# Attention strips of four planes: one transfer per head group for q and k, two for the output

**Profile.** The page is one execution under the profiler, slowest core; times in us unless marked ns, Lnnn a source line. Parts: engine busy times, 40 slices in busy tenths (PEclk is TensorE's granted clock), DMA queues, the critical chain, the costliest instruction groups (busy, mean ns, idle before and its releaser), DMA issues.

```text
span 1473.6 us, 25744 instructions
## 1 busy us (share of the span) xinstructions
PE 1383.0 (94%) x7593; PEld 709.9 (48%) x7593; DVE 1100.6 (75%) x1919; ACT 1004.0 (68%) x1700; POOL 492.0 (33%) x636
## 2 busy tenths in 40 slices
PE   7989999999999999999999999999999999999886
PEld 4444444544445454454545444454544445454375
DVE  4868778687877878697877869787786878777263
ACT  0656678777677777667777777777776777877433
POOL 3112324233443423343341433334233334423133
PEclk9999999999999999999999999999999999999799
DMA  6030302112120311212031221103121120310000
GB/s 137 13 59 16 58 17 47 27 39 39 31 40 16 59 21 42 34 32 38 15 61 19 44 32 36 33 15 61 19 49 29 36 35 12 56 19 24 8 8 15
DMA packets 54486, 51.24 MB, mean 35 GB/s; under 512 B 10264, under 2 KB 36376, under 8 KB 54424
## 3 DMA queue, kind: packets, MB, share of 16 engines
q1 hardware_dynamic: 54432, 50.57, 18.1%
HBM read 11.68 MB, written 4.19 MB: 11 GB/s over the span
## 4 chain that ended last, share of the span: by engine, by line
PE 61%; DVE 20%; ACT 8%; issue 7%; SPq 2%; POOL 1%; DMA 1%; DVEq 0%; ACTq 0%; POOLq 0%
PE fill_ps L488 25%; PE o_ps L629 12%; PE sT_ps L597 10%; DVE maxes L1137 9%; PE s_ps L616 3%; DVE gated L1110 2%; PE fill_ps L504 2%; PE fill_ps L448 2%; ACT acts L816 2%; DVE o_chan L1017 2%; ACT probs L903 2%; PE fill_ps L525 2%; ACT L816 1%; DVE gated L1103 1%; ACT L903 1%
## 5 line engine op out<-in xcount | busy, mean ns | idle before, releaser
L1137 DVE TENSOR_REDUCE maxes<-s_ps 128x2 f32<-128x1024 f32 x506 | 615.1, 1216 | 262.9 <-PE s_ps L616 262.0
L903 ACT ACTIVATE probs<-sT_ps 128x512 f32<-128x512 f32 x1024 | 556.5, 598 | 293.8 <-PE sT_ps L597 291.8
L597 PE MATMUL sT_ps<-q_rows,k_rows 26*128 26x512 f32 x1024 | 276.5, 497 | 13.0 <-ACT probs L903 9.9
L629 PE MATMUL o_ps<-probs,v_cols 128*16 128x512 f32 x2048 | 275.4, 610 | 1.6 <-ACT o_group L811 1.6
L597 PEld LDWEIGHTS sT_ps<-q_rows,k_rows 26*128 26x128 f32 x1024 | 103.1, 182 | 337.1 <-issue 191.6
L616 PE MATMUL s_ps<-k_rows,q_rows 24*128 24x512 f32 x1012 | 253.0, 496 | 11.9 <-DVE maxes L1137 9.5
L488 PE MATMUL fill_ps<-hid_a,h1T 128*128 128x512 f32 x720 | 216.8, 427 | 20.7 <-DVE hid_a L1024 14.1
L488 PE MATMUL fill_ps<-hid_a,h2T 128*128 128x512 f32 x696 | 209.8, 418 | 0.0
L488 PEld LDWEIGHTS fill_ps<-hid_a,h1T 128*128 128x128 f32 x720 | 125.0, 192 | 82.2 <-issue 50.0
L488 PEld LDWEIGHTS fill_ps<-hid_a,h2T 128*128 128x128 f32 x696 | 119.7, 190 | 39.2 <-issue 21.6
L1370 POOL TENSOR_TENSOR hid_a<-acts,hid_a 128x512 fp32r<-128x512 f32 x30 | 43.1, 1457 | 263.8 <-DVE hid_a L1024 259.5
(11 more groups left out here) (205 smaller groups left out, 1749.3 us busy)
## 6 DMA issues: line engine op xcount, KB each, us to landing
q_rows<-q_split SPq DMA_DIRECT2D x256, 48.0 KB
k_rows<-k_split SPq DMA_DIRECT2D x256, 48.0 KB
o_chan<-o_group SPq DMA_DIRECT2D x256, 32.0 KB
x_in<-in_L_attn_x SPq DMA_DIRECT2D x16, 256.0 KB, 2.8
x_res<-in_L_attn_x SPq DMA_DIRECT2D x16, 256.0 KB, 3.2
out_x<-y_out SPq DMA_DIRECT2D x15, 256.0 KB, 3.1
q_rows<-max_rows SPq DMA_DIRECT2D x128, 8.0 KB
gated<-in_L_ffn_h_w SPq DMA_DIRECT2D x1, 1024.0 KB, 8.4
```

Source lines behind the costliest of these rows:

```text
L597: nc.tensor.matmul(sT_ps[:, sT_bank(u), :], k_rows[strip, g, P * kt:P * kt + P], q_rows[strip, g, :], start=True, stop=True).then_inc(sT_d ...
L629: last = nc.tensor.matmul(o_ps[32 * i:32 * i + 2 * D, :], v_cols[:, kt, 4 * g + i, :], probs[:, t % 2, i, :], start=(kt == 0), stop=(kt == 3))
L903: nc.scalar.activation(probs[:, t % 2, i, :], sT_ps[:, sT_bank(u), :], ACT.Exp, scale=SCALE).then_inc(exp_done, 1)
L1137: nc.vector.reduce_max(maxes[:, g % 2, qt, i:i + 2], banks, AX.X).then_inc(max_done, 1)
```

**Starting point.**

| | before |
|---|---|
| median of 3 runs | 1481.59 us (1477.61 to 1482.79) |
| profiled execution: its time, its span | 1475.68 us, 1473.6 us |
| TensorE busy / its weight loads | 94% / 48% of the span |
| VectorE, ScalarE, GpSimd busy | 75%, 68%, 33% |
| DMA: moved, share of the 16 engines | 51.24 MB, 18.1% |
| q_rows<-q_split, k_rows<-k_split | 256 issues each, 48.0 KB |
| o_chan<-o_group | 256 issues, 32.0 KB |
| q_rows<-max_rows | 128 issues, 8.0 KB |
| chain that ended last | TensorE 61%, VectorE 20%, ScalarE 8%, issue 7%, DMA 1% |

**Reference program.**

```python
qkv = (x @ qkv_w + qkv_b).reshape(b, n, 3, H, D)        # H = 16, D = 8
q, k, v = jnp.moveaxis(qkv, 2, 0)
attn = jax.nn.softmax(jnp.einsum('bnhd,bmhd->bhnm', q, k) * scale, axis=-1)
out = jnp.einsum('bhnm,bmhd->bnhd', attn, v).reshape(b, n, c) @ proj_w + proj_b
...
x = x + _layernorm(attention(_layernorm(x)))
h = silu(lin(x, w1) * s1) * (lin(x, w2) * s2)           # 128 -> 512
h = gelu(lin(h, h1)); h = gelu(lin(h, h2))              # 512 -> 512, twice
x = x + _layernorm(lin(h, w3))                          # 512 -> 128
```

**Change tried.** A strip now has 32 rows: four planes for each of 8 channels, channel by channel. q_split and k_split get a fourth plane, set once to zeros and ones. The row maxima overwrite two rows of the fourth plane of q_rows (rows 3 and 7 of a strip) and meet ones there; the other rows of that plane are zero in q_rows. A whole head group of q or of k moves in one transfer of 256 KB. v_cols has four columns per channel (value, one, zero, zero), and the output and its sums move in two transfers with a partition step of four. The transfers that placed the rows of ones and the clearing of o_ps go away, and GpSimd sets the constants.

```diff
-QROWS = 3 * D
+PLANES = 4
...
-        v_cols = sb("v_cols", [P, NT, H, 2 * D])
+        v_cols = sb("v_cols", [P, NT, H, PLANES * D])
...
-        q_split = sb("q_split", [P, 3, N], F32R)
-        k_split = sb("k_split", [P, 3, N], F32R)
+        q_split = sb("q_split", [P, PLANES, N], F32R)
+        k_split = sb("k_split", [P, PLANES, N], F32R)
...
-            sp.wait_ge(consts_pool, 5)
-            for row in range(QROWS, QROWS + MROWS):
-                sp.dma_start(k_rows[row::STRIP, :, :].bitcast(F32), ones_rows).then_inc(ones_placed, 16)
...
                 wait_apart(sp, (q_split_done, j + 1), (sT_done, (j - 1) * 64 + 16 * g + 16))
-                for i in range(4):
-                    h = 4 * g + i
-                    strip = slice(STRIP * i, STRIP * i + QROWS)
-                    sp.dma_start(q_rows[strip, g, :].bitcast(F32), q_split[D * h:D * h + D].bitcast(F32)).then_inc(kq_moved[g], 16)
+                heads = slice(STRIP * g, STRIP * g + STRIP)
+                sp.dma_start(q_rows[:, g, :].bitcast(F32), q_split[heads].bitcast(F32)).then_inc(kq_moved[g], 16)
                 wait_apart(sp, (k_split_done, j + 1))
-                for i in range(4):
-                    h = 4 * g + i
-                    strip = slice(STRIP * i, STRIP * i + QROWS)
-                    sp.dma_start(k_rows[strip, g, :].bitcast(F32), k_split[D * h:D * h + D].bitcast(F32)).then_inc(kq_moved[g], 16)
+                sp.dma_start(k_rows[:, g, :].bitcast(F32), k_split[heads].bitcast(F32)).then_inc(kq_moved[g], 16)
...
-                    sp.dma_start(q_rows[QROWS + m::STRIP, g, :].bitcast(F32),
+                    sp.dma_start(q_rows[PLANES * m + 3::STRIP, g, :].bitcast(F32),
                                  max_rows[4 * m:4 * m + 4, g % 2, :].bitcast(F32)).then_inc(max_moved[g], 16)
...
-                for i in range(4):
-                    h = 4 * g + i
-                    sp.dma_start(o_chan[D * h:D * h + D], o_group[32 * i:32 * i + 2 * D, :]).then_inc(o_moved, 16)
+                for plane in (1, 0):
+                    sp.dma_start(o_chan[STRIP * g:STRIP * g + STRIP, plane, :], o_group[plane::PLANES, :]).then_inc(o_moved, 16)
...
-                strip = slice(STRIP * i, STRIP * i + QROWS + MROWS)
+                strip = slice(STRIP * i, STRIP * i + STRIP)
...
-                    strip = slice(STRIP * i, STRIP * i + QROWS)
+                    strip = slice(STRIP * i, STRIP * i + STRIP)
...
-                    last = nc.tensor.matmul(o_ps[32 * i:32 * i + 2 * D, :], v_cols[:, kt, 4 * g + i, :], probs[:, t % 2, i, :],
+                    last = nc.tensor.matmul(o_ps[STRIP * i:STRIP * i + STRIP, :], v_cols[:, kt, 4 * g + i, :], probs[:, t % 2, i, :],
...
-            nc.vector.memset(o_ps[:], 0.0).then_inc(zeros_dve, 1)
...
-            pool_ops.memset(ones_rows, 1.0).then_inc(consts_pool, 1)
-            pool_ops.memset(v_cols[:, :, :, 1:2 * D:2], 1.0).then_inc(consts_pool, 1)
...
+            pool_ops.memset(q_split[:, 3, :].bitcast(F32), 0.0).then_inc(consts_pool, 1)
+            pool_ops.memset(k_split[:, 3, :].bitcast(F32), 1.0).then_inc(consts_pool, 1)
+            pool_ops.memset(v_cols[:].rearrange("p k h d -> p (k h d)"), 0.0).then_inc(consts_pool, 1)
+            pool.wait_ge(consts_pool, 6)
+            pool_ops.memset(v_cols[:, :, :, 1::PLANES], 1.0).then_inc(consts_pool, 1)
...
-                    last = pool_ops.tensor_tensor(v_cols[:, kt, 4 * g:4 * g + 4, 0:2 * D:2], src, bias, ALU.add)
+                    last = pool_ops.tensor_tensor(v_cols[:, kt, 4 * g:4 * g + 4, 0::PLANES], src, bias, ALU.add)
```

More of the change, by code:

```diff
@@ L146, in build @@
         max_rows = sb("max_rows", [4 * MROWS, 2, N], F32R)
-        ones_rows = probs[0:4, 0, :, :]
-        v_cols = sb("v_cols", [P, NT, H, 2 * D])
+        v_cols = sb("v_cols", [P, NT, H, PLANES * D])
         hid_a = sb("hid_a", [P, 2, HC, N], F32R)
@@ L205, in build @@
         small_loaded = sem("small_loaded")
-        ones_placed = sem("ones_placed")
         consts_pool = sem("consts_pool")
-        zeros_dve = sem("zeros_dve")
         wT_turned = sem("wT_turned")
@@ L317, in wait_apart @@
                 ready.append((q, v))
-            eng.wait_ge(consts_pool, 5)
+            eng.wait_ge(consts_pool, 7)
             for q, v in ready:
@@ L433, in _ @@
         def _(pe):
-            pe.wait_ge(consts_pool, 5)
+            pe.wait_ge(consts_pool, 7)
             pe.wait_ge(w_lo, 1)
@@ L588, in transposed_scores @@
                 if isinstance(b, int) and b == 0 and t == 0 and i == 0:
-                    pe.wait_ge(ones_placed, 16 * MROWS)
-                    pe.wait_ge(zeros_dve, 1)
                     pe.wait_ge(max_done, 2 * LEAD)
@@ L609, in scores @@
                 if qt == 0 and half == 0:
-                    wait(pe, kq_moved[g], 128 * (j + 1))
+                    wait(pe, kq_moved[g], 32 * (j + 1))
                 first = isinstance(b, int) and b == -1
@@ L809, in empty_o @@
                 act.wait_ge(pv_done, 16 * j + 4 * g + 4)
-                wait(act, o_moved, 64 * (4 * j + g))
+                wait(act, o_moved, 32 * (4 * j + g))
                 nc.scalar.activation(o_group[:], o_ps[:], ACT.Identity).then_inc(o_emptied, 1)
@@ L1056, in other @@
                 if 8 <= u < 12 and valid(b - 1):
-                    dve.wait_ge(o_moved, 256 * b)
+                    dve.wait_ge(o_moved, 128 * b)
                     part = slice(P * (u - 8), P * (u - 7))
@@ L1067, in other @@
                     wait_apart(dve, (emptied["act"], fill_count(b, "q", "act")),
-                               *((kq_moved[g], 128 * (b + 1)) for g in range(G)))
+                               *((kq_moved[g], 32 * (b + 1)) for g in range(G)))
                     nc.vector.tensor_copy(q_split[:, 0:2, :], twice(turned)).then_inc(q_hi_done, 1)
@@ L1300, in finish @@
             def finish():
-                dve.wait_ge(o_moved, 64 * 4 * B)
+                dve.wait_ge(o_moved, 32 * 4 * B)
                 z_split_o(0)
```

**After the run.** The kernel now needs 0.7% less time.

Five runs of the changed kernel gave a median of 1466.66 us (1461.77 to 1468.62), five of the kernel before 1477.61 us (1475.42 to 1482.79): ratio 0.993, 95% interval 0.9908 to 0.9953. The kernel became faster by 0.7%. The profiled execution took 1463.63 us with a span of 1461.8 us.

What follows compares the result with a forecast made beforehand. TensorE, busy for 94% of the span, was taken to set the time. From 1481.6 us, minus 1.4 at the end, plus 1 for loads, came about 1481 us; stated 1480.5 us, 8 chances in 10 between 1474 and 1488 us.

Steps and rivals of the forecast that it cites:

- The queue feeds transfers early enough: SyncE queue: six transfers per head group for fourteen free it but move almost nothing on TensorE's path; one 1.5 us wait.
- the steady elements: Steady work: TensorE waits for a DMA only once, 1.5 us; a third more q and k bytes add no wait.
- The end: Tail: four o_chan issues take 2.79 us, TensorE stands 2.67 us for q_split; two issues fewer give back 1.4 us.
- The start: First k issues end at 22.2 us, warm-up products at 25.6 us, so an earlier landing is not used.
- The wider products: Score products: 32 rows cost nothing; value loads of 32 columns take 107 ns, mostly hidden, 0 to 3 us over 2048.
- The rival: Value products go at their loads' pace, each paying 13.4 ns: 27 us, 1509 us; less than one chance in ten.

Runs made afterwards that it cites:

- the one that only starts later: Kernel before with ten more warm-up products ahead of the first scores, steady work some 2.5 us later: median 1473.89 us, ratio 1.0001.
- the wide score rows alone: Kernel before with both score products contracting over 32 rows of each strip (24 and 26 before), q_rows and k_rows cleared once: 1473.57 us, ratio 0.9984.

**Why the prediction was wrong.**

The main cause: the lasting gain is 4.2 us (± 0.5), and it comes from the SyncE queue, above all in the first batch element. The measured medians of five runs each differed by 10.9 us, but both lay off what more runs gave: those of the kernel before 2.6 to 3.7 us above its later medians, those of the changed kernel 2.5 us under its later one, at a higher mean granted clock of TensorE (0.9848 for 0.9819). With twelve runs of the changed kernel against 29 of the kernel before, the medians differed by 4.8 us (ratio 0.9962, interval 0.9942 to 0.9982). The lasting part is read at equal clock, from a line of span against mean granted clock through all 135 runs with one level for each kernel. With all transfers cut into four again and everything else of the change kept, the kernel stood at a span of 1471.8 us at a clock of 0.982, where the changed kernel stood at 1467.1 and the kernel before at 1471.0 to 1471.3.

**"The queue feeds transfers early enough" was the step that failed.** The prediction found one wait of 1.5 us on the maxima's DMA, counted it to the steady work, and took the freeing of the queue for almost nothing. But it was no steady work. In the list of waits of the kernel before another one stood beside it: TensorE for ScalarE's copy to o_group, 1.6 us, also once. In the timeline that copy had itself stood 2.24 us for a DMA, since the output of a head group was queued behind eight moves of q and k, at some 0.7 us of issue each. Both fall in the first batch element, which runs in about 73 us where later ones take 84.5, while the issuing takes as long as ever. Laid side by side, the two traces part there by 3.5 us. The same stretch of work takes 20.3 to 20.5 us in all four kernels that issue q and k in pieces of 24 rows and 16.9 us in all three traces with one transfer each for q and k; with the changed kernel's transfers cut in four it is 19.7 us. A wait on the copy of another engine can be a DMA wait at second hand.

**In the steady elements the forecast was right.** An undisturbed element takes 84.55 us before and 84.58 us after. Freeing the queue is worth nothing there.

**The end was sized right locally.** Two output transfers fewer were forecast to give 1.4 us; TensorE's wait for q_split shrank by 1.8 us. From the last row-maximum reduction to the end, at the same granted clock of 0.90, the kernel before took 122.2 us and the changed kernel 120.4 us in one trace each. With the four output transfers (and the 16-column values) put back it took 121.1 us, although the wait for q_split was back at its old size, and over all runs that kernel was only 0.4 us (± 0.6) slower at equal clock. So the output transfers are worth 0.4 to 0.7 us by these figures; why not the whole 1.8 us was not found.

**The start was right too.** The fixed warm-up products end after the first k transfers are issued in both kernels, and TensorE waits for no DMA there, so the shorter issuing of k is not used.

**The wider products cost no more than was allowed.** The forecast allowed 0 to 3 us. A load of 32 columns takes 108 ns (94 for 16; 107 was estimated), and the product behind it keeps its 609 ns. With the 32-column values alone in the old kernel the ratio was 0.9998, and at equal clock it was 0.8 us (± 0.5) slower. The rival, that each value product pays the whole 13.4 ns of the longer load (27 us), is thereby out. The Trainium skill, "TensorE: Matmul & The Clock Gate", section "LDWEIGHTS (loading the stationary operand)", says that the columns set the time of a load and the contracted rows do not; the traces agree for the columns, with 94 and 108 ns for 16 and 32 of them, and nearly for the rows, with 181 to 182 ns for 128 columns at 24, 26 and 32 rows and 188 to 192 ns at 128 rows (the loads of h1T and h2T).

**The baseline and the clock were not in the sum.** The forecast started from 1481.6 us, the median of three runs, and its own sum gives 1481.2 us, 0.7 us over the 1480.5 us that it states. Over the 58 later runs of the kernel before, the medians were 1473.9 and 1475.0 us, and single runs lay between 1468.8 and 1483.5 us. Most of this scatter goes along with the mean granted clock, 1.08 us for 0.001. So of the 13.8 us between the forecast and the 1466.66 us measured, some 7 us lie in the starting value, some 3 us in the lasting gain (4.2 us for 1.1 forecast), and the remaining 4 us or so go along with the higher clock of the five runs. Each fall from 2.4 to 1.2 GHz costs about 1.6 us and comes just behind a thin spot in TensorE's work; between 160 and 1320 us two traces of the very same changed kernel had one fall and six. The Trainium skill, "TensorE: Matmul & The Clock Gate", section "Part 1: The HAM clock gate (the "warmup" mystery)", says of the warm-up that the clock monitor does not restart with a kernel and that its effect varies from run to run. The trace agrees: in the warm-up, from 20 to 24 us, the granted clock was 0.50 in one execution of the changed kernel and 1.00 in another. A sum from the lasting parts (3.5 us in the first element, 0.4 to 1.8 at the end) on the true level would have been about 1470 us.

**What stays open.** All six kernels that were tried had a somewhat higher mean clock than the kernel before in the same runs, by 0.0010 to 0.0052, even the one that only starts later (0.0022, with a standard error of 0.0014). The largest, 0.0052 with the wide products and the cut transfers, is clear of the scatter; the wide values alone and the wide score rows alone gave 0.0022 each, at about two standard errors. Whether wider products spare some falls was not settled; for the changed kernel itself the second, larger comparison leaves 0.0010 (± 0.0010), worth 1 us, and its 17 runs of both comparisons against all 58 later ones of the kernel before leave 0.0026 (± 0.0009), worth 3 us.

**What to carry to other kernels.**

Follow a wait to its root: an engine that waits for a copy may wait for the DMA queue in front of that copy, and a queue with slack in steady work can still be late in the first round, where less work fills the time. In this kernel fewer, larger transfers paid in such places alone. Before a difference of half a per cent is explained, compare the mean granted clock of every run, and set the kernels side by side at equal clock; two traces of one kernel can differ by as much as the change.

**What the runs showed of the hardware that was not expected.**

- A value product at 128x512 kept 609 ns when its stationary part grew from 16 to 32 columns, and score products kept 495 to 497 ns when their rows grew from 24 and 26 to 32.
- One transfer of 256 KB from q_split or k_split occupied the queue for 0.6 us in the median (1.5 us at most), about as long as one of the four of 48 KB that it replaces (0.7 us); it landed after 3.8 to 4.1 us.
- A thin spot of 0.96 us of waiting, in 4 us with some 3 us of work, is followed by a fall of the clock in one execution and not in another, in the same kernel at the same step.
